# Routed rows scattered into page order by the store, the slot lists made by one-hot products

**Profiler page.** One profiled execution on the slowest core, in us unless ns is written; L12 is line 12 of the kernel. 1 busy time (PEld: TensorE's weight loads), 2 busy tenths in 40 slices (PEclk: granted clock), 3 DMA queues, 4 the chain that ended last, 5 costly groups with the idle time before them and its releaser, 6 DMA issues. The chain is left out here.

```text
span 2884.4 us, 53902 instructions
## 1 busy us (share of the span) xinstructions
PE 2638.6 (91%) x21045; PEld 1905.0 (66%) x21045; DVE 1770.8 (61%) x2996; ACT 827.0 (29%) x1667; POOL 571.1 (20%) x560
## 2 busy tenths in 40 slices
PE   2788889999999899999999899898998998998998
PEld 1566545555554444545445798797987998987985
DVE  7999765555724677777776441577621777414773
ACT  3788641111321100000000321343321344212431
POOL 2000000000000000000000042575071772334760
PEclk9899999999999999999999589999699997899995
DMA  5454536777600575555443301233411334312333
GB/s 137 133 149 143 141 118 203 215 222 230 199 25 1 165 180 158 172 158 157 145 132 82 114 19 29 73 94 95 153 28 37 94 95 118 99 29 67 94 87 129
DMA packets 368431, 340.18 MB, mean 118 GB/s; under 512 B 52104, under 2 KB 336493, under 8 KB 365626
## 3 DMA queue, kind: packets, MB, share of 16 engines
q1 hardware_dynamic: 324468, 282.51, 32.2%
q0 software_dynamic: 23648, 51.54, 6.4%
q10 hardware_dynamic: 20070, 2.64, 0.6%
HBM read 211.09 MB, written 125.50 MB: 117 GB/s over the span
## 5 line engine op out<-in xcount | busy, mean ns | idle before, releaser
L1960 PE MATMUL psum<-r_wd,room_a 128*128 128x512 fp8e4 (+1 forms) x2600 | 566.6, 374 | 0.9 <-ACT r_ht L286 0.9
L1960 PEld LDWEIGHTS psum<-r_wd,room_a 128*128 128x128 f16 x2600 | 241.8, 97 | 293.1 <-ACT r_ht L286 1.1
L2764 PE MATMUL psum<-x_nodes,m_weights 128*128 128x256 f16 x2304 | 271.1, 275 | 0.0
L2782 PE MATMUL psum<-m_weights,room_a 128*128 x2304 | 267.2, 273 | 0.7 <-DVE room_a L2570 0.7
L2352 POOL DMA_INDIRECT x_nodes<-agg_rows,m_b x192 | 203.0, 1058 | 234.7 <-DMA agg_rows<-m_edge_room 177.1
L2782 PEld LDWEIGHTS psum<-m_weights,room_a 128*128 128x128 f16 x2304 | 225.1, 98 | 27.6 <-issue 1.5
L2764 PEld LDWEIGHTS psum<-x_nodes,m_weights 128*128 x2304 | 223.7, 99 | 25.8
L2552 DVE SCALAR_TENSOR_TENSOR m_edge_room<-psum,m_sc,m_b1s 128x512 f32<-128x512 f32 x192 | 144.2, 751 | 157.1 <-PE psum L2764 156.2
L2438 DVE SCALAR_TENSOR_TENSOR m_edge_room<-psum,m_rvec,m_edge_room 128x256 f16<-128x256 f32 (+1 forms) x75 | 36.2, 483 | 296.1 <-ACT m_edge_room L2639 296.1
L2364 POOL DMA_INDIRECT y_rows<-room_a,m_b x192 | 190.9, 994 | 126.9 <-DVE room_a L2570 96.1
L2343 POOL DMA_INDIRECT slot_list<-m_b,m_at_list x150 | 158.8, 1059 | 279.3 <-DVE m_at_list L2526 234.5
(11 more groups left out here) (373 smaller groups left out, 4070.2 us busy)
## 6 DMA issues: line engine op xcount, KB each, us to landing
r_wd<-packed_sym SPq DMA_DIRECT2D x120, 640.0 KB, 4.2
packed_counts<-strip SPq DMA_DIRECT2D x21, 1800.0 KB, 7.8
sym_blocks<-packed_counts SPq DMA_DIRECT2D x88, 384.0 KB, 4.8
packed_sym<-sym_blocks SPq DMA_DIRECT2D x84, 384.0 KB, 3.5
m_edge_room<-y_rows SPq DMA_DIRECT2D x48, 384.0 KB, 4.0
w_stage<-in_L_gnn_strong_W SPq DMA_DIRECT2D x12, 1024.0 KB, 6.5
m_weights<-in_L_gnn_strong_W SPq DMA_DIRECT2D x24, 512.0 KB, 9.1
agg_rows<-m_edge_room SPq DMA_DIRECT2D x72, 128.0 KB, 1.7
```

The costliest lines, as they stand in the source:

```text
L1960: m = pe.matmul(bank[pair[b]][:, 0:2 * cw], h16[:, part, p0 + i, :], f_[:, 2 * b:2 * b + 2, :], start=(p0 + i == 0 and part == 0), stop=(p ...
L2764: m = pe.matmul(o_, w_, x[:, y_, kb, :], start=(kb == 0 and part == 0 and y_ == 0), stop=(kb == KB - 1 and part == 1))
L2782: m = pe.matmul(out_bank(t)[:, 0:H], hid[j % 2][y_][:, at:at + P], w_, start=(f == 0 and part == 0 and y_ == 0), stop=(f == FB - 1 and par ...
```

**Old kernel.**

| what | before |
|---|---|
| median of 3 runs | 2882.03 us (2877.2 to 2883.97) |
| profiled execution | 2886.59 us, its span 2884.4 us |
| TensorE busy | 2638.6 us, 91% of the span |
| VectorE, ScalarE, GpSimd busy | 1770.8, 827.0, 571.1 us |
| chain that ended last, TensorE's share by line | L2721 (`edges`) 14%, L2764 (`hidden`) 9%, L2782 (`outputs`) 8%, L2744 (`turn_page`) 2% |
| sums of layer 0, 1674 to 1811 us | TensorE busy 136.79 of 137.00 us, granted clock 1.00 |
| from the sums to the first page, 1811 to 1824 us | TensorE busy 1.74 of 13.00 us, granted clock 0.59 |
| pages of layer 0, 1824 to 2005 us | TensorE busy 180.76 of 181.00 us, granted clock 0.99 |
| VectorE, `place` of `assign` (L2516, 128x400 f32) | 0.57 us |
| plain load `m_edge_room<-y_rows` (384 KB) | 4.0 us from issue to landing |
| plain store `agg_rows<-m_edge_room` (128 KB) | 1.7 us from issue to landing |

**Task.**

```python
h = x @ W_in + b_in
for l in range(L):
    agg = segment_sum(h[src], dst, N) / deg
    logits = concatenate([h, agg], -1) @ router_W[l] + router_b[l]
    vals, idx = top_k(logits, 2)
    gate_dense = zeros_like(logits).at[rows, idx].set(softmax(vals, -1))
    weak = relu(einsum('nh,ehf->nef', agg, weak_W[l]) + weak_b[l])
    sh = relu(einsum('nh,ehf->nef', agg, strong_W1[l]) + strong_b1[l])
    strong = einsum('nef,efh->neh', sh, strong_W2[l]) + strong_b2[l]
    moe = einsum('ne,neh->nh', gate_dense, concatenate([weak, strong], 1))
    h = h + sigmoid(h @ conf_W[l] + conf_b[l]) * moe
return h @ W_out + b_out
```

**Modification.**

`agg_rows`, `slot_list` and the gathers go. As soon as a tile's rows are summed, GpSimd scatters them twice, once for each choice, from one of now 6 buffers straight to their slots in a new tensor `slot_rows`, which is set to zero once at the start of the block (8192 rows of 1 KB). When the last scatter of a layer has landed, SyncE loads the 32 pages plainly, four ahead. The scatter of results still needs the inverse, from slots to rows of `y_rows`: each slot number is split by 128 into two parts, VectorE compares both parts with a counter (`slot_ones`, five groups of 10 of the 50 column tiles), and TensorE multiplies the one-hot matrices (`sum_slots`, 50 products of 128x128 by 128 columns into bank 6) after tiles 6 to 10 of the sums; `list_slots` turns the sums into row numbers. The pages' codes are worked out in `assign`.

```diff
-    LIST_AT = 20
-
-    agg_rows = [nc.dram_tensor(f"agg_rows{l}", (N, 2 * H), F16).ap() for l in range(NLAY)]
-    slot_lists = [nc.dram_tensor(f"slot_list{l}", (P * SLOTS, 4), I32).ap() for l in range(NLAY)]
+    NCT = 2 * NT
...
-            AR = 4
+            AR = 6
...
             GR = 4
-            g_in = [sem(f"gathered{k}", c) for k in range(GR)]
+            g_in = [sem(f"page_in{k}", c) for k in range(GR)]
...
-                vec.memset(fld[:, :, 0], 0).then_inc(steps.handle, steps.up())
-                vec.memset(fld[:, :, 2], 8 * 2).then_inc(steps.handle, steps.up())
-                vec.memset(fld[:, :, 3], 0).then_inc(steps.handle, steps.up())
-                mark["list_made"] = steps.n
+                vec.memset(b2[:, 0:NPR, :], 0.0).then_inc(steps.handle, steps.up())
+                mark["blank"] = steps.n
...
             def sp_first():
                 sp.dma_start(xpark, xroom).then_inc(parked, 16)
-                sp.wait_ge(list_made, 4)
-                sp.wait_ge(steps.handle, mark["list_made"])
-                for l in range(NLAY):
-                    sp.dma_start(slot_lists[l].rearrange("(p s) f -> p (s f)", p=P), fld.rearrange("p s f -> p (s f)")).then_inc(list_blank, 16)
+                sp.wait_ge(steps.handle, mark["blank"])
+                blank = b2[:, 0:NPR, :].rearrange("p e f -> p (e f)").bitcast(F16)
+                rows_ = NPR * 2 * H // (2 * H)
+                sp.dma_start(slot_rows.rearrange("(p r x) f -> p r (x f)", p=P, x=rows_),
+                             blank[:, None, :].to_broadcast([P, SLOTS // rows_, rows_ * 2 * H])).then_inc(rows_blank, 16)
...
-                for k in range(NT):
-                    if k == LIST_AT:
-                        sp.wait_ge(list_out, 32 * NT * (l + 1))
-                        sp.dma_start(fld.rearrange("p s f -> p (s f)"), slot_lists[l].rearrange("(p s) f -> p (s f)", p=P)).then_inc(list_in, 16)
-                    r_ = rows_of(k)
-                    sp.wait_ge(e_rows_low, l * NT + k + 1)
-                    sp.dma_start(agg_rows[l][k * P:k * P + r_, :], rows16[k % AR][0:r_, :]).then_inc(agg_out[k % AR], 16)
+                for r in range(AR):
+                    sp.wait_ge(agg_out[r], agg_stores(l, r, NT))
+                for j in range(PAGES):
+                    if j >= GR:
+                        sp.wait_ge(p_turned, l * PAGES + j - GR + 1)
+                    sp.dma_start(rows[j % GR], slot_rows[j * PG:(j + 1) * PG, :].rearrange("(s p) f -> p s f", p=P)).then_inc(g_in[j % GR], 16)
...
             def pool_layer(l):
                 if l == 0:
-                    pool.wait_ge(list_blank, 16 * NLAY)
+                    pool.wait_ge(rows_blank, 16)
                 pool.wait_ge(e_slots, l + 1)
                 for i in range(NT):
                     r_ = rows_of(i)
+                    pool.wait_ge(e_rows_low, l * NT + i + 1)
                     for k in range(2):
-                        pool.indirect_dma_start(out=slot_lists[l], out_offset=bass.IndirectOffsetOnAxis(ap=at_list[0:r_, k, i:i + 1], axis=0),
-                                                in_=put[0:r_, k, i, :], in_offset=None).then_inc(list_out, 16)
-
-                def gather(j):
-                    if j >= PAGES:
-                        return
-                    if j >= GR:
-                        pool.wait_ge(p_turned, l * PAGES + j - GR + 1)
-                    for s in range(SUB):
-                        pool.indirect_dma_start(out=rows[j % GR][s], out_offset=None, in_=agg_rows[l],
-                                                in_offset=bass.IndirectOffsetOnAxis(ap=fld[:, j * SUB + s, 0:1], axis=0)).then_inc(g_in[j % GR], 16)
-
-                pool.wait_ge(list_in, 16 * (l + 1))
-                for r in range(AR):
-                    pool.wait_ge(agg_out[r], agg_stores(l, r, NT))
-                for j in range(GR):
-                    gather(j)
+                        pool.indirect_dma_start(out=slot_rows, out_offset=bass.IndirectOffsetOnAxis(ap=at_list[0:r_, k, i:i + 1], axis=0),
+                                                in_=rows16[i % AR][0:r_, :], in_offset=None).then_inc(agg_out[i % AR], 16)
+                pool.wait_ge(l_listed, l + 1)
                 for j in range(PAGES):
-                    gather(j + GR)
                     for s in range(SUB):
                         pool.wait_ge(p_y, (l * PAGES + j) * SUB + s + 1)
-                        pool.indirect_dma_start(out=y_rows[l], out_offset=bass.IndirectOffsetOnAxis(ap=fld[:, j * SUB + s, 1:2], axis=0),
+                        pool.indirect_dma_start(out=y_rows[l], out_offset=bass.IndirectOffsetOnAxis(ap=y_row[:, j * SUB + s:j * SUB + s + 1], axis=0),
                                                 in_=ysb[j % 2][s], in_offset=None).then_inc(y_out[j % 2], 16)
 
...
-                    vec.tensor_tensor(place, picks, packs[:, None, None, :].to_broadcast([P, 2, NT, NE]), ALU.mult).then_inc(steps.handle, steps.up())
-                    settle()
-                    vec.tensor_reduce(slots[:, 1], place, axis=AX.X, op=ALU.add).then_inc(steps.handle, steps.up())
-                    settle()
-                    vec.tensor_copy(put[:, :, :, 2], slots[:, 1]).then_inc(steps.handle, steps.up())
...
+                    vec.tensor_copy(at_list[:], sl).then_inc(e_slots, 1)
                     vec.tensor_scalar(sf, sl, 1.0 / P, 0.5 / P - 0.5, ALU.mult, ALU.add).then_inc(steps.handle, steps.up())
                     settle()
                     vec.tensor_scalar(sf, sf, MAGIC, None, ALU.add).then_inc(steps.handle, steps.up())
                     settle()
-                    vec.tensor_scalar(sf, sf, MAGIC, float(1 - P * SLOTS), ALU.subtract, ALU.mult).then_inc(steps.handle, steps.up())
-                    settle()
-                    vec.scalar_tensor_tensor(at_list[:], sl, float(SLOTS), sf, ALU.mult, ALU.add).then_inc(e_slots, 1)
+                    vec.tensor_scalar(sf, sf, MAGIC, None, ALU.subtract).then_inc(steps.handle, steps.up())
+                    halves16 = slot16.rearrange("p x (k t) -> p x k t", k=2)
+                    vec.tensor_copy(halves16[:, 1], sf).then_inc(steps.handle, steps.up())
+                    vec.scalar_tensor_tensor(halves16[:, 0], sf, float(-P), sl, ALU.mult, ALU.add).then_inc(steps.handle, steps.up())
+                    settle()
+                    by_page = [P, PAGES, NE]
+                    vec.tensor_tensor(paged[:, 0], starts[:, :, None].to_broadcast(by_page), S[:, None, :].to_broadcast(by_page), ALU.is_ge).then_inc(steps.handle, steps.up())
+                    vec.tensor_tensor(paged[:, 1], a3[:, None, :].to_broadcast(by_page), starts[:, :, None].to_broadcast(by_page), ALU.is_gt).then_inc(steps.handle, steps.up())
+                    settle()
+                    vec.tensor_tensor(paged[:, 0], paged[:, 0], paged[:, 1], ALU.mult).then_inc(steps.handle, steps.up())
+                    settle()
+                    vec.tensor_tensor(paged[:, 0], paged[:, 0], packs[:, None, :].to_broadcast(by_page), ALU.mult).then_inc(steps.handle, steps.up())
+                    settle()
+                    vec.tensor_reduce(paged[:, 1, :, 0], paged[:, 0], axis=AX.X, op=ALU.add).then_inc(steps.handle, steps.up())
+                    settle()
+                    vec.tensor_copy(codes, paged[:, 1, :, 0]).then_inc(steps.handle, steps.up())
+                    mark["codes", l] = steps.n
+                    settle()
+
...
+                def slot_ones(g):
+
+                    ts = slice(g * ONES, (g + 1) * ONES)
+                    if g:
+                        vec.wait_ge(l_summed, l * NCT // ONES + g)
+                    vec.tensor_tensor(ones_lo, slot16[:, 0, ts, None].to_broadcast([P, ONES, P]), count16[:, None, :].to_broadcast([P, ONES, P]),
+                                      ALU.is_equal).then_inc(l_ones, 1)
+                    vec.tensor_tensor(ones_hi, slot16[:, 1, ts, None].to_broadcast([P, ONES, SLOTS]), count16[:, None, 0:SLOTS].to_broadcast([P, ONES, SLOTS]),
+                                      ALU.is_equal).then_inc(steps.handle, steps.up())
+                    settle()
+                    vec.tensor_scalar(marked[:, :, 0, :], ones_hi, node, None, ALU.mult).then_inc(l_ones, 1)
+                    vec.tensor_tensor(marked[:, :, 1, :], ones_hi, choice16[:, ts, None].to_broadcast([P, ONES, SLOTS]), ALU.mult).then_inc(l_ones, 1)
+
+                def list_slots():
+
+                    node_, choice_ = (INVERSE[:, x_ * SLOTS:(x_ + 1) * SLOTS] for x_ in range(2))
+                    flat = paged.rearrange("p x j e -> p (x j e)")
+                    a_, b_ = flat[:, 0:SLOTS], flat[:, SLOTS:2 * SLOTS]
+                    vec.wait_ge(l_summed, (l + 1) * NCT // ONES)
+                    vec.tensor_copy(a_, node_).then_inc(steps.handle, steps.up())
+                    settle()
+                    vec.scalar_tensor_tensor(b_, a_, 0.0, unused, ALU.is_equal, ALU.mult).then_inc(steps.handle, steps.up())
```

(105 more changed lines are left out.)

**Outcome.** New time over old: 1.0066, so slower.

The changed kernel takes 2900.11 us (median of 8 runs, 2896.11 to 2901.66); the kernel before, beside it, 2880.58 us. The ratio is 1.0066, with a 95% interval of 1.0055 to 1.0077: slower, by about 19 us. The profiled execution took 2896.23 us, with a span of 2894.4 us. Its expert block starts at 1606 us, that of the kernel before at 1614 us. The change touches nothing ahead of that block, and in the profiled executions of the four kernels of the experiments it starts anywhere from 1606 to 1611 us, so the two traces are compared from the first sum on.

The account below looks back on a forecast made before the run. TensorE was taken to bound the kernel, busy through layer 0's sums and pages. Products adding 9.5 us, less 5 us won in the gap, gave 4.5 us longer: 2886.5 us, range 2876 to 2895.

Parts of the forecast that it names:

- within 0.2%: Whole kernel: time stays within 0.2% of the kernel before, chance 0.42; faster had 0.2, slower 0.38.
- the gap between the last sum and the first pages: TensorE's wait for gathers, 34.1 us in three layers: to shrink by 1.7 us a layer, 5 us in all.
- the landing of the last scatter: End of a layer's sums: page load issues 2.5 us after the last scatter starts, as at the layer's end.
- The page load: Before the first page: a plain load of 256 KB, estimated at 3.2 us because 384 KB took 4.0 us.
- GpSimd's wake-up: After the last sum, ahead of the first scatter: about 0.7 us to wake GpSimd.
- The products' price: TensorE during sums: 50 products a layer cost 8.4 us in three layers, 9.5 us with start-up of the groups.
- VectorE's comparisons: During the sums: an estimated 3.5 to 4 us a group, fitting between two tiles of about 5.5 us.
- the zeroing: Zeroing 8 MB for the slots ends before the scatters begin.
- No gain between pages: In the pages: TensorE is busy throughout, so taking 64 gathers a layer off GpSimd is worth nothing.
- The forecast's fast case: Scatter and load land quickly, gap shrinks 5 us a layer, products hide in full: ends near 2873 us; no chance given.

**Why the prediction was wrong.**

Forecast were 2886.5 us, 2876 to 2895, with "within 0.2%" as the likeliest case; the kernel took 2900.11 us, 0.66% longer than the kernel before beside it. From the first sum on, the traces differ by 17.8 us. The list products on TensorE make up about 9.3 of them and were foreseen. The main cause of the miss is the gap between the last sum and the first pages: it was to shrink by 5 us in three layers and grew by 7.1, because the last tile's two scatters, of 53 rows each, landed late.

- **The step that failed was the landing of the last scatter.** It was put at 2.5 us from the start of the instruction to the issue of the page load, read at the layer's end, where a scatter of results is followed by a plain load. That scatter has 128 rows; the one that the pages wait for has 53, since the last tile of 3125 nodes is not full. It took 6.0, 6.9 and 6.1 us in the three layers, and each of the two scatters held GpSimd for 1.56 us instead of 0.97. With the last tile scattered over all 128 partitions, the load was issued 2.43 us after the scatter's start, the gap was 14.9 us shorter in three layers, and the time fell to 2885.9 us, a ratio of 1.0007 to the kernel before instead of 1.0066; with 64 rows the landing took 2.28 us. So the borrowed duration was right for a full tile, and wrong for the tile that ends the chain.
- **53 rows were slow because they went out as one engine's work.** 64 rows land as fast as 128, so it is not the missing partitions. A store of these 53 rows in the kernel before moved at 10 to 29 GB/s and its packets took 6.3% of the time of 16 DMA engines, about a sixteenth; made 128 rows long, it reached 391 GB/s and 70.8%, and took 1.69 us instead of 4.05. At the end of the slow 53-row scatter the share was 5.8%, in the 64-row scatter 61.8%. The Trainium skill, DMA: Bandwidth & Descriptors, section "Why a DMA increments its semaphore by 16 and not by 1", says that a transfer is given the largest number of engines, up to 16, that divides its slowest dimension. By that, 53, a prime, gets one engine and 64 gets 16. This case's traces agree with their shares of 6.3% and 5.8% for 53 rows. Only 53, 64 and 128 rows were run, so which other counts are slow is not shown.
- **The clue stood in the trace of the kernel before.** There the last store took 4.05 us while the median store of the same line took 1.7, and its tile had 53 partitions. The forecast counted that wait as part of the gap that the change would remove, and did not ask why it was long. The kernel before with only this store made whole takes 2878.32 us, ratio 0.9976, and its gap is 7.1 us shorter in three layers: the part of the gap that could be won was the tail's and could be had without the change.
- **The gap's other links were nearly right.** The page load was put at 3.2 us and took 2.8 to 2.9; GpSimd's wake-up was put at 0.7 us and took 0.3. Both kernels with a whole last transfer have nearly the same gap, 46.5 us (scatter and plain load) and 47.3 (store and gathers) from the last sum to the second page in three layers. The shorter chain is worth about 0.8 us once its tail is mended, not 5, and 0.8 is no more than single layers of one kernel differ by (15.21 to 16.25 us).
- **After the longer gap TensorE also ran slower in two of the three layers, for which the forecast had no term.** Of the 7.1 us, 5.6 are waits of TensorE. It was granted 0.50 of its clock, the lower of its two levels (1.2 and 2.4 GHz), while it waited from 1809.4 to 1815.3 us in layer 0. The other 1.4 us lie in the first page's 24 `hidden` products, at 4.81, 4.70 and 3.51 us against 4.00, 3.96 and 3.62 before, with a granted clock of 0.53, 0.54 and 0.63 against 0.59, 0.59 and 0.62 from the first turned page to their end. With the whole last scatter, and so the shorter gap, these products took 3.62, 4.38 and 3.82 us.
- **The products' price was right.** It was forecast as 9.5 us, from 50 products of 0.056 us a layer and some start-up. The groups cost 0.55 to 0.77 us each, 3.1 us in layer 0, or about 9.3 us in three layers. With 45 of a layer's 50 products left out the ratio to the kernel before fell from 1.0066 to 1.0033, which is 9.5 us and known to some 5 us; the traces show the sums 9.1 us shorter.
- **VectorE's comparisons and the zeroing cost nothing to be seen, as forecast.** With the comparisons kept and 45 of 50 products gone, tiles of sums are 5.51 us apart, where a tile alone takes 5.46. From the start of the block to the first sum the traces have 57.2 us before and 57.4 after.
- **No gain between pages, as forecast.** With the 64 gathers of a layer taken off GpSimd, its busy time fell from 571.1 to 382.7 us, and the stretch of the pages changed by less than 1 us in each layer.
- **The forecast's fast case was added up wrongly.** A gap shorter by 5 us in each of three layers, with the products hidden in full, would end near 2867 us and not 2873. It bears on nothing here, since neither condition came true.
- **What stays open:** the sums grew by 10.7 us, 1.4 us more than the groups explain. About 1.1 of that lies in the first two tiles and the routing products right after them in layers 1 and 2, where the granted clock was 0.88 and 0.87 instead of 0.91 and 0.90. The first two tiles of layer 0 took 12.05 us in the kernel before and 13.45 us in the same kernel with its last store made whole, so this is not put down to the change.

**What to carry to other kernels.**

When a duration is borrowed from another transfer, match its shape to that of the transfer that ends the chain, and look at the last, partial tile first. Before rebuilding a chain through memory, try its last piece as a whole tile, with the extra rows sent where nobody reads: here that alone won 7 us in the kernel before. Work that was put into a stretch where TensorE never waits was paid in full here, so it has to buy back more than its own length somewhere else; 9.3 us of products bought 0.8.

**What the runs showed of the hardware that was not expected.**

- A scatter of 53 rows showed about 240 packets, one of 64 rows 32 and one of 128 rows 48. Most of the 240, 226, are under 512 B; the rows stand in 14 larger ones, against 16 for 64 rows and 32 for 128. What the small ones are for is not shown. The 53 rows also held GpSimd for 1.56 us, against 0.91 and 0.97.
- While VectorE makes its comparisons, GpSimd's scatter instructions take up to 1.97 us instead of 0.97, as in these two rows of the changed kernel's timeline, the first during a group's comparisons and the second just after all of them:

```profile
1724.12 1.97 POOL L2367 DMA_INDIRECT slot_rows<-m_edge_room,m_at_list  x1 [2.38 <-DVE m_edge_room L2447]
...
1730.13 0.97 POOL L2367 DMA_INDIRECT slot_rows<-m_edge_room,m_at_list  x1 [2.16 <-DVE m_edge_room L2447]
```

GpSimd idles over 2 us a tile there, so it costs nothing. The Trainium skill, GPSIMD Engine Reference, lists in section "1. Specifications" GpSimd's interfaces to the on-chip memory as shared with VectorE, with contention when VectorE has two inputs there. The comparisons are such instructions, and the rows agree; no run here took the comparisons away.
